# Own-row sums on VectorE, a new order on TensorE, mask 0 loaded ahead of batch 1, and the scores of batch 0 amid batch 1's dot products

## The chip, the cores and the metric

One Trainium2 chip runs the kernel on all 8 of its cores, each with its own slice of the work and no exchange between them. The metric is the device time in microseconds (us) of the slowest core. The engines of a core are called TensorE (PE in the profile), VectorE (DVE), ScalarE (ACT), GpSimd (POOL) and SyncE (SP, which here only starts DMA transfers).

## The reference

A graph attention layer followed by a mixture of dense experts, both with a residual:

```
x   : (8 batches, 1024 nodes, 128)     adj : (8, 1024, 1024) int32
n   = layernorm(x)
h   = n @ W.T
e   = leaky_relu((h @ a_left)[:, :, None] + (h @ a_right)[:, None, :], 0.2)
e   = where(adj == 0, -1e9, e)
x1  = x + softmax(e) @ h
n1  = layernorm(x1)
w   = softmax(mean(n1, over batches) @ Wr + br)             # (1024, 8 experts)
y_e = bn2(relu-chain of n1 through W1[e], W2[e]) @ Wo[e] + bo[e]
out = x1 + sum_e w[:, e] * y_e
```

## The kernel before

Each core owns 128 of the 1024 rows (nodes) of every batch. For attention it needs all 1024 nodes of a batch as columns, so it loads `x_t` (8 tiles of 128 x 128, 512 KB) and its 128 rows of the adjacency (`adj_t`, 512 KB) for each of 8 batches, its own rows once (`own`, 512 KB) and the weights (`w_raw`, 1.5 MB). All loads are issued in one hand-written order by SyncE.

The order of every engine is written out by hand; semaphores tie them together. For batch b:

- VectorE: `batch_stats` (4 instructions that give mean and variance of 8 tiles), `batch_variance`, then `node_sums` (8 dot products of a tile with `wr_b`: one score per node, before scaling).
- GpSimd: `rstd` (a power of -1/2 over 128 x 8 values), `node_scores` (the product r_kept = r_raw * rstd), `scaled` (xs = x * rstd, 128 x 1024 values). For batches 0 and 1 `node_scores` is VectorE's.
- TensorE: `row_scores` (8 transposes that spread r_kept along rows of two PSUM banks, then 2 matmuls that add the mask).
- ScalarE: `non_edges` (the mask from `adj_t`), `rising` (line 432, the rising part of the leaky relu, with the own-row score `l_col` as bias), `exponentials`, `copy_pT` (two copies of transposed probabilities out of PSUM), `copy_attT`.
- VectorE: `scores` (line 621: sum of both parts and the row maximum), `row_reciprocal`, `residual`.
- TensorE: `transpose_probs` (8), `attend` (8 matmuls in full precision, line 862), `project`, `keep_x1` (line 886).

The two score banks exist once, so `row_scores(b + 1)` waits for `scores(b)`. The loop on TensorE is, for stage s = 0 to 7: `row_scores(s + 1)`, `project(s - 1)`, `tokens` in stages 4 and 6, `transpose_probs(s)`, `attend(s)`, `keep_x1(s - 1)` in stages 1 to 4, `output_shifts` in stages 3 and 4. From the end of the last stage on TensorE runs the experts (lines 917 to 967), almost without a pause.

The own-row score of a batch (`l_raw`, one dot product with `wl_b` per batch) is computed on VectorE for batches 0 to 2 (`L_DVE = 3`). For batches 3 to 7 TensorE transposes five tiles of `own` (line 1005, behind `row_scores(0)`, where it waits for the load of `own`), ScalarE copies them to `ownT`, and TensorE multiplies them with `wl_col` in stage 1 (line 878). `keep_warm(n)` (line 842) issues n matmuls on constants whose results nobody reads.

Of the kernel before, what the change touches and what calls it, by code (L numbers as in the profile page):

```python
# [8 lines left out]
P = 128  # L9
# [22 lines left out]

L_DVE = 3


def gat_moe(nc, x_pairs, x_own, adj, smalls, weights, out):
# [14 lines left out]
    with ctx:  # L51
# [20 lines left out]
        Wc_views = sb("Wc_views", [P, 2 * D + 1])  # L72
        WcT, wl_b, wl_col = Wc_views[:, 0:D], Wc_views[:, D:2 * D], Wc_views[:, 2 * D:]
# [60 lines left out]
        ownT = a2[:, 0:2].rearrange("p a n -> p (a n)").rearrange("p (b n) -> p b n", n=P)  # L134
# [11 lines left out]
        l_ps = bank[:, 7, 3 * P:3 * P + B - L_DVE]  # L146
        meanT_ps, logits_ps = bank[:, 5, 2 * P:3 * P], bank[:, 5, 3 * P:3 * P + E]
        routeT_ps = bank[0:E, 5, 2 * P:3 * P]
        shift_T_ps, shift_ps = bank[:, 5, 3 * P:3 * P + E], bank[0:E, 4, 0:P]
# [25 lines left out]
        shift_T_psum = sem("shift_T_psum")  # L175
        shift_T_ready = sem("shift_T_ready")
# [108 lines left out]
        def _(sp):  # L285
# [13 lines left out]
            for i, part in enumerate((x_first_loaded, x_loaded[0])):  # L299
                pairs = slice(i * TP // 2, (i + 1) * TP // 2)  # L300
                sp.dma_start(x_t[:, 0].rearrange("p (t n) -> p t n", t=TP)[:, pairs],
                             x_pairs[0, :, pairs].rearrange("p t d e -> p t (d e)")).then_inc(part, 16)
                if i == 0:
                    sp.dma_start(small[:], smalls).then_inc(small_loaded, 16)
            load_x(1)
            load_adj(0)
# [18 lines left out]
        def _(pool):  # L325
# [7 lines left out]

            def rstd(b):
                pool.wait_ge(n_var_ready, b + 1)

                if b >= 3:
                    pool.wait_ge(r_ready, b - 2)
                    pool.wait_ge(l_ready, b - 2)
                tt(n_rstd[:, b % 3], n_var[:, b % 2], minus_half[:, 0:T], ALU.pow).then_inc(n_rstd_ready, 1)  # L340

            def node_scores(b):

                pool.wait_ge(n_rstd_ready, b + 1)
# [63 lines left out]
            rstd2(3)  # L408
            pool.wait_ge(wo_hi_ready, 1)
# [4 lines left out]
        def _(act):  # L414
# [77 lines left out]
            copy(Wc_views[:], bank[:, 4, 0:2 * D + 1]).then_inc(Wc_ready, 1)  # L492
# [68 lines left out]
        def _(dve):  # L561
# [13 lines left out]
            def batch_variance(b):  # L575
                dve.wait_ge(n_stats_ready, b + 1)
                if b >= 2:
                    dve.wait_ge(n_rstd_ready, b - 1)
                v.tensor_scalar(n_var[:, b % 2].rearrange("p (t e) -> p t e", e=2), n_stats[:, b % 2, :, 2:6:3], 1.0 / D, LN_EPS,  # L579
                                ALU.mult, ALU.add).then_inc(n_var_ready, 1)  # L580

# [12 lines left out]
            def own_sum(b):  # L594

                dot(b, 0, wl_b, xw_one[:], l_raw[:, b:b + 1]).then_inc(lw_ready, 1)

            def own_sums():

                dve.wait_ge(l_psum, 1)  # L600
                v.tensor_copy(l_raw[:, L_DVE:], l_ps).then_inc(lw_ready, 1)

            def own_score(b):
                dve.wait_ge(lw_ready, min(b, L_DVE) + 1)
                dve.wait_ge(n_rstd_ready, b + 1)
                if b >= 2:
                    dve.wait_ge(relu_ready, b - 1)
# [92 lines left out]
            def output_shifts():  # L700
                dve.wait_ge(shift_T_psum, 2)
                v.tensor_tensor(shift_T[:], shift_T_ps, bo_T, ALU.add).then_inc(shift_T_ready, 1)

# [34 lines left out]
            batch_variance(0)  # L738
# [9 lines left out]
            batch_variance(1)  # L748
            node_sums(1, range(1, T))
# [3 lines left out]
            scores(0)  # L753
            batch_stats(2)
            node_sums(2, range(1))
            batch_variance(2)
            node_sums(2, range(1, T))
            own_sum(2)
            for s in range(1, B):
# [5 lines left out]
                if s + 1 == L_DVE:  # L765
                    own_sums()
                if s + 1 < B:
                    own_score(s + 1)
                if s in (5, 7):
                    tokens_lo((s - 5) // 2)  # L770
                if s == 5:
                    output_shifts()
                if s + 2 < B:
                    batch_stats(s + 2, range(1, TP))
                    node_sums(s + 2, range(1))
                    batch_variance(s + 2)
                    node_sums(s + 2, range(1, 3))
                if s == B - 1:
# [42 lines left out]
        def _(pe):  # L821
# [32 lines left out]
            def attend(b):  # L854

                pe.wait_ge(xs_ready, b + 1)
                if b >= 1:
                    pe.wait_ge(attT_ready, b)
                for t in range(T):
# [5 lines left out]
            def project(b):  # L865
# [4 lines left out]
                if b == 4:  # L870
                    pe.wait_ge(shift_T_ready, 1)
                mm(att_ps, attT[:, b % 2], WcT, start=True, stop=True).then_inc(att_psum, 1)  # L872

            def own_rows():

                pe.wait_ge(ownT_ready, 1)
                for i in range(B - L_DVE):
                    last = mm(l_ps[:, i:i + 1], ownT[:, i], wl_col, start=True, stop=True)
                last.then_inc(l_psum, 1)

            def keep_x1(b):

                pe.wait_ge(x1_ready, b + 1)
                if b >= B // 2:
# [3 lines left out]
            def tokens(q):  # L888

                if q >= 1:  # L890
                    pe.wait_ge(xlo_ready, q)
                for b in (2 * q, 2 * q + 1):
# [86 lines left out]
            def output_shifts(part):  # L979
# [3 lines left out]
                pe.wait_ge(x1_ready, 3 + part)  # L983
                for e in range(part * E // 2, (part + 1) * E // 2):
# [9 lines left out]
            mm(bank[:, 4, D:2 * D], a_cols[:, 0:1].to_broadcast([P, P]), Wc[:], start=True, stop=True)  # L994
            mm(bank[:, 4, 2 * D:2 * D + 1], Wc[:], a_cols[:, 0:1], start=True, stop=True).then_inc(Wc_psum, 1)
# [8 lines left out]
            for i in range(B - L_DVE):  # L1004
# [47 lines left out]
            for tick in range(6, UNITS + 1):  # L1052
# [6 lines left out]
                if tick == 9:  # L1059

                    pe.wait_ge(rtb_ready, 2)
                    nc.tensor.transpose(shift_ps, shift_T[:], ident[:]).then_inc(shift_psum, 1)
# [41 lines left out]
```

## Time and profile before

| | |
|---|---|
| median of 3 runs | 107.5 us (106.64 to 107.62) |
| the profiled execution | 107.05 us |
| its span, first to last instruction, slowest core | 105.3 us (core 7) |
| spans of the 8 cores | 102.9 to 105.3 us |
| busy share on core 7 | PE 88%, DVE 70%, ACT 58%, POOL 44% |
| mean granted TensorE clock | 1.000 on cores 1, 2, 3, 5; 0.999 on core 4; 0.983 to 0.984 on cores 0, 6, 7 |

The difference between the profiled execution's time and its span, 1.75 us, lies outside the instructions. A granted clock of 1.00 means that TensorE had its full clock in that stretch, 0.50 half of it. The stretches after about 63 us are the experts; the stages of attention lie between 21 and 63 us; what lies ahead of 21 us is the start-up.

### The profile page before, as it was taken

To read this page: it belongs to the slowest core of one execution; us is meant where nothing else is said; L and a number is where in the kernel's file an instruction comes from. 1 tells how busy PE (TensorE), PEld (TensorE's weight loads), DVE (VectorE), ACT (ScalarE), POOL (GpSimd) and SP (SyncE) were. 2 spreads that over 40 slices of the span, in tenths; PEclk is the share of its full clock that TensorE was granted. 3 is DMA by queue.
4 is the path that set the end of the run, shared out by engine and by line. 5 is a ranking of instruction groups with operands and counts; after the bars stand their busy time and mean duration, and the time that the engine had idled before them with its cause. 6 is when DMAs were issued, how large, how long until landed. Compare 5 with 4: busy or idle time off the path is not lost.

```text
span 105.3 us, 1794 instructions; the slowest of 8 cores (102.9 to 105.3 us)
## 1 busy us (share of the span) xinstructions
PE 92.3 (88%) x540; PEld 73.9 (70%) x540; DVE 73.3 (70%) x289; ACT 61.5 (58%) x103; POOL 46.6 (44%) x52
## 2 busy tenths in 40 slices
PE   3559929969997979899798999999999999999990
PEld 3459909959996969699677896767555475766660
DVE  0189959758898999698918853252648777789870
ACT  4011778097969799695999856889720242322200
POOL 4099890853567786593998880650000000000000
PEclk9999997599999999999999999999999999999999
DMA  0989999999936465000000000000000000002002
GB/s 25 220 255 338 274 342 372 302 290 364 321 140 204 195 174 237 0 0 0 3 0 6 0 0 0 0 0 0 0 0 6 0 0 3 0 0 100 0 0 100
DMA packets 3321, 11.24 MB, mean 107 GB/s; under 512 B 368, under 2 KB 752, under 8 KB 3184
## 3 DMA queue, kind: packets, MB, share of 16 engines
q1 hardware_dynamic: 3312, 11.13, 33.0%
q8 instruction: 4, 0.07, 0.3%
q14 instruction: 5, 0.04, 0.1%
HBM read 10.61 MB, written 0.52 MB: 106 GB/s over the span
## 4 chain that ended last, share of the span: by engine, by line
PE 68%; DMA 11%; issue 8%; ACT 6%; SPq 3%; DVE 1%; ACTq 0%; DVEq 0%
PE bank L862 13%; PE bank L933 12%; DMA own<-x_own 11%; PE bank L831 6%; PE bank L940 5%; PE bank L917 4%; PE bank L919 4%; ACT probsT L416 4%; PE bank L918 4%; PE bank L837 3%; PE bank L842 2%; PE bank L947 2%; PE bank L944 2%; PE bank L945 2%; ACT slope_part L432 2%
## 5 line engine op out<-in xcount | busy, mean ns | idle before, releaser
L472 ACT ACTIVATE a<-bank,bn_t,bn_s 128x512 f32<-128x512 f32 x16 | 12.4, 777 | 16.6 <-PE bank L919 16.6
L862 PE MATMUL bank<-probsT,xs 128*128 128x128 f32 x128 | 16.1, 279 | 4.0 <-ACT probsT L416 4.0
L862 PEld LDWEIGHTS bank<-probsT,xs 128*128 128x128 f32 x128 | 15.0, 192 | 5.3 <-issue 4.1
L340 POOL TENSOR_TENSOR n_rstd<-n_var,minus_half 128x8 f32<-128x8 f32 x8 | 13.2, 1644 | 10.2 <-DVE n_var L579 10.2
L933 PE MATMUL bank<-a,w_raw 128*128 128x512 f32 x30 | 15.4, 595 | 0.0
L584 DVE CUSTOM_DVE_ANT_0 y_out<-x_t,wr_b 128x128 f32<-128x128 f32 x64 | 15.0, 283 | 0.3 <-ACT wr_b L490 0.3
L354 POOL TENSOR_TENSOR xs<-x_t,n_rstd 128x1024 f32<-128x1024 f32 x8 | 15.2, 1906 | 0.0
L571 DVE BATCH_NORM_STATS2 n_stats<-x_t 128x6 f32<-128x256 f32 x32 | 11.7, 413 | 4.9 <-DMA x_t<-x_pairs 4.9
L432 ACT ACTIVATE slope_part<-bank,l_col 128x1024 f32<-128x1024 f32 x8 | 8.9, 1116 | 7.5 <-PE bank L837 7.5
L621 DVE CUSTOM_DVE_ANT_0 score<-bank,slope_part 128x1024 f32<-128x1024 f32 x8 | 9.7, 1213 | 1.9 <-ACT slope_part L432 1.9
L917 PE MATMUL bank<-xT_hi,w_hi 128*128 128x512 f32 x16 | 10.5, 656 | 0.0
L842 PE MATMUL bank<-ident 128*128 128x128 f32 x44 | 8.8, 376 | 1.6 <-POOL ident L331 1.6
L441 ACT ACTIVATE probs<-score,neg_max 128x1024 f32<-128x1024 f32 x8 | 9.2, 1154 | 0.4 <-DVE neg_max L621 0.3
L842 PEld LDWEIGHTS bank<-ident 128*128 128x128 f32 x44 | 8.2, 283 | 1.6 <-POOL ident L331 1.6
L423 ACT ACTIVATE mask<-adj_t,big 128x1024 bf16<-128x1024 int32 x8 | 9.2, 1156 | 0.0
L831 PE MATMUL bank<-ident,r_kept 128*128 128x128 f32 x64 | 9.2, 291 | 0.0
L416 ACT ACTIVATE probsT<-bank 128x512 f32<-128x512 f32 x16 | 8.6, 596 | 0.0
L683 DVE SCALAR_TENSOR_TENSOR a_g<-bank,neg_t,route_b 128x512 f32<-128x512 f32 x9 | 6.7, 749 | 2.6 <-PE bank L933 1.9
L851 PE MATMUL bank<-ident,probs 128*128 128x128 f32 x64 | 8.3, 273 | 0.0
L831 PEld LDWEIGHTS bank<-ident,r_kept 128*128 128x128 f32 x64 | 8.1, 152 | 0.0
L633 DVE SCALAR_TENSOR_TENSOR x<-bank,row_rcp,own 128x128 f32<-128x128 f32 x8 | 2.8, 350 | 7.3 <-PE bank L872 6.5
L683 DVE SCALAR_TENSOR_TENSOR a_g<-a,neg_t,route_b 128x512 f32<-128x512 f32 x6 | 4.3, 750 | 4.9 <-PE bank L940 2.6
(131 smaller groups left out, 172.9 us busy)
## 6 DMA issues: line engine op xcount, KB each, us to landing
adj_t<-adj SPq DMA_DIRECT2D x8, 512.0 KB, 8.3
x_t<-x_pairs SPq DMA_DIRECT2D x7, 512.0 KB, 7.4
w_raw<-weights SPq DMA_DIRECT2D x1, 1536.0 KB, 17.5
x_t<-x_pairs SPq DMA_DIRECT2D x2, 256.0 KB, 4.4
own<-x_own SPq DMA_DIRECT2D x1, 512.0 KB, 11.5
out_T<-y_out SPq DMA_DIRECT2D x1, 256.0 KB, 2.1
out_T<-y_out SPq DMA_DIRECT2D x2, 128.0 KB, 2.0
small<-smalls SPq DMA_DIRECT2D x1, 117.0 KB, 4.1
```

Of the source, the lines that this page charges most:

```text
L340: tt(n_rstd[:, b % 3], n_var[:, b % 2], minus_half[:, 0:T], ALU.pow).then_inc(n_rstd_ready, 1)
L354: tt(xs[:, b % XS_SLOTS].rearrange("p (t e) d -> p t e d", e=2), pair_view(x_t[:, b % X_SLOTS]), n_rstd[:, b % 3].rearrange("p (t e) -> p ...
L416: return nc.scalar.activation(dst, src, ACT.Copy)
L432: nc.scalar.activation(slope_part[:, b % 2], rb, ACT.Relu, bias=l_col[:, b % 2:b % 2 + 1], scale=1.0 / KEEP).then_inc(relu_ready, 1)
L472: nc.scalar.activation(a1[:, k % A1_SLOTS], bank[:, k % 2], ACT.Relu, bias=bn_t[:, e:e + 1], scale=bn_s[:, e:e + 1]).then_inc(a1_ready, 1)
L571: last = v.bn_stats(n_stats[:, b % 2, t], x_t[:, b % X_SLOTS, t * 2 * D:(t + 1) * 2 * D])
L584: return v.tensor_tensor_reduce(products, pair_view(x_t[:, b % X_SLOTS])[:, t // 2, t % 2], weights, 1.0, 0.0, ALU.mult, ALU.add, out)
L831: mm(rb[:, t * P:(t + 1) * P], r_kept[:, b % 2, t:t + 1].to_broadcast([P, P]), ident[:], start=(t % 4 == 0), stop=False, is_transpose=True)
L842: mm(bank[:, 5, 0:P], ident[:], ident[:], start=True, stop=True)
L862: last = mm(attT_ps, xs[:, b % XS_SLOTS, t], probsT[:, b % 2, t * P:(t + 1) * P], start=(t == 0), stop=(t == T - 1))
L917: mm(bank[:, k % 2], w1_hi[:, cols], xT_hi[:, half(h)], start=True, stop=False)
L933: mm(bank[:, 2 + k % 2], w_raw[:, 1, e * P:(e + 1) * P], a1[:, k % A1_SLOTS], start=True, stop=True).then_inc(z2_ready, 1)
```

## The change

It does the following.

1. Own-row sums: all eight are dot products on VectorE. The five transposes of `own`, the two copies on ScalarE, the ten matrix passes of `own_rows`, `wl_col` and the copy `own_sums` are gone. `own_sum(s + 2)` stands in stage s behind the third dot product of `node_sums(s + 2)`.
2. The variance (a tensor_scalar of 128 x 8) goes from VectorE to GpSimd for all batches, ahead of `rstd`; the product that gives `l_col` goes from VectorE to GpSimd for batches 2 to 7.
3. TensorE's order: the 6 + 4 keep-warm matmuls around `second_scales` become 3 behind it; in stage 0 `transpose_probs(0)` stands ahead of `row_scores(1)`; `keep_x1`, `tokens` and `output_shifts` (now three parts in stages 3 to 5) stand between `transpose_probs` and `attend`.
4. The output shifts are copied out of PSUM by ScalarE in stage 6 and added to the bias by GpSimd late, instead of by VectorE in stage 5.
5. SyncE: the adjacency of batch 0 is issued ahead of `x_t` of batch 1, and the adjacency of batch 2 ahead of `own`.
6. VectorE: `scores(0)` stands behind the fourth of batch 1's eight dot products; before it stood behind `node_scores(1)`.

```diff
-            load_x(1)
             load_adj(0)
+            load_x(1)
             load_adj(1)
             load_x(2)
+            load_adj(2)
             sp.dma_start(own[:], x_own).then_inc(own_loaded, 16)
-            load_adj(2)
...
+            def variance(b):
+                pool.wait_ge(n_stats_ready, b + 1)
+                nc.gpsimd.tensor_scalar(n_var[:, b % 2]..., n_stats[:, b % 2, :, 2:6:3], D * LN_EPS, 1.0 / D,
+                                        ALU.add, ALU.mult).then_inc(n_var_ready, 1)
             def rstd(b):
+                variance(b)
...
+            def own_score(b):
+                pool.wait_ge(lw_ready, b + 1)
+                pool.wait_ge(relu_ready, b - 1)
+                tt(l_col[:, b % 2:b % 2 + 1], l_raw[:, b:b + 1], n_rstd[:, b % 3, 0:1], ALU.mult).then_inc(l_ready, 1)
...
                     node_scores(b)
+                    own_score(b)
                 scaled(b - 1)
...
-            act.wait_ge(ownT_psum, 1)
-            copy(ownT[:, 0:4].rearrange("p b n -> p (b n)"), bank[:, 6])
-            copy(ownT[:, 4:B - L_DVE].rearrange("p b n -> p (b n)"), bank[:, 7, 0:(B - L_DVE - 4) * P]).then_inc(ownT_ready, 1)
...
+                if s == 6:
+                    act.wait_ge(shift_T_psum, 3)
+                    copy(shift_T[:], shift_T_ps).then_inc(shift_T_psum_read, 1)
...
             node_sums(1, range(1))
-            batch_variance(1)
-            node_sums(1, range(1, T))
+            node_sums(1, range(1, 4))
+            scores(0)
+            node_sums(1, range(4, T))
             own_sum(1)
             own_score(1)
             node_scores(1)
-            scores(0)
             batch_stats(2)
...
-                if s + 1 == L_DVE:
-                    own_sums()
-                if s + 1 < B:
-                    own_score(s + 1)
...
-                if s == 5:
-                    output_shifts()
...
                     node_sums(s + 2, range(1))
-                    batch_variance(s + 2)
                     node_sums(s + 2, range(1, 3))
+                    own_sum(s + 2)
...
-            keep_warm(6)
             second_scales()
-            keep_warm(4)
+            keep_warm(3)
 
             row_scores(0)
-
-            pe.wait_ge(own_loaded, 16)
-            pe.wait_ge(s2_b_ready, 2)
-            for i in range(B - L_DVE):
-                last = nc.tensor.transpose(bank[:, 6 + i // 4, (i % 4) * P:(i % 4 + 1) * P], own[:, L_DVE + i], ident[:])
-            last.then_inc(ownT_psum, 1)
             keep_warm(7)
             for s in range(B):
+                if s == 0:
+                    transpose_probs(0)
                 if s + 1 < B:
                     row_scores(s + 1)
...
                     project(s - 1)
+                if s >= 1:
+                    transpose_probs(s)
                 if s in (4, 6):
                     tokens((s - 4) // 2)
-                transpose_probs(s)
-                if s == 1:
-                    own_rows()
+                if 2 <= s <= B // 2 + 1:
+                    keep_x1(s - 2)
+                if s in (3, 4, 5):
+                    output_shifts(s - 3)
...
                 attend(s)
-                if 1 <= s <= B // 2:
-                    keep_x1(s - 1)
-                if s in (3, 4):
-                    output_shifts(s - 3)
```

## Rows read from the trace of the kernel before

**Rows 1.** Chain that ended last, core 7, in order: start, us, what.

```profile
4.34 11.51 DMA own<-x_own
...
19.07 1.67 PE bank L831 x8
20.74 0.45 PE bank L837 x2
```

**Rows 2.** TensorE's wait for the own rows, timeline, core 4, then core 6.

```profile
14.46 0.77 PE L1005 MATMUL bank<-ident,own 128*128 128x128 f32 x5 [0.73 <-DMA own<-x_own]
```

```profile
15.27 0.87 PE L1005 MATMUL bank<-ident,own 128*128 128x128 f32 x5 [2.46 <-DMA own<-x_own]
```

**Rows 3.** Busy time of the engines, then PEclk, DMA share, GB/s, core 7.

```profile
17.00:21.00 4.00, 4.00 (x21) 3.75 (x21) 3.42 (x25) 1.58 (x4) 2.13 (x3) 0.57 0.99 327
```

**Rows 4.** Start-up, timeline of core 7: keep-warm, mask 0, relu 0, scores 0.

```profile
7.96 2.71 PE L842 MATMUL bank<-ident 128*128 128x128 f32 x12
...
12.12 1.15 ACT L423 ACTIVATE mask<-adj_t,big 128x1024 bf16<-128x1024 int32 x1
...
14.04 1.12 ACT L432 ACTIVATE slope_part<-bank,l_col 128x1024 f32<-128x1024 f32 x1 [0.77 <-PE bank L837]
...
15.89 1.21 DVE L621 CUSTOM_DVE_ANT_0 score<-bank,slope_part 128x1024 f32<-128x1024 f32 x1
```

**Rows 5.** Loads of core 7 issued at 2.10, 2.57 and 16.04 us.

```profile
x_t<-x_pairs SPq DMA_DIRECT2D x1, 512.0 KB, 6.4
adj_t<-adj SPq DMA_DIRECT2D x1, 512.0 KB, 7.8
...
x_t<-x_pairs SPq DMA_DIRECT2D x1, 512.0 KB, 10.8
```

**Rows 6.** Core 3's load issued at 2.57 us.

```profile
adj_t<-adj SPq DMA_DIRECT2D x1, 512.0 KB, 9.0
```

**Rows 7.** GpSimd's xs beside VectorE's r_kept of batch 1, and of batch 0.

```profile
9.48 0.17 DVE L614 TENSOR_TENSOR r_kept<-r_raw,n_rstd 128x8 f32<-128x8 f32 x1
...
14.04 1.90 POOL L354 TENSOR_TENSOR xs<-x_t,n_rstd 128x1024 f32<-128x1024 f32 x1
...
14.69 1.27 DVE L614 TENSOR_TENSOR r_kept<-r_raw,n_rstd 128x8 f32<-128x8 f32 x1 [0.31 <-issue]
```

**Rows 8.** Stages, TensorE, chain of core 7.

```profile
27.38 1.01 PE bank L878 x10
...
40.73 0.11 PE bank L886
40.84 0.79 PE bank L985 x8
```

**Rows 9.** Line 432 in stages 0, 4 and 6, timeline of core 7.

```profile
21.21 1.11 ACT L432 ACTIVATE slope_part<-bank,l_col 128x1024 f32<-128x1024 f32 x1 [2.63 <-PE bank L837]
...
43.03 1.12 ACT L432 ACTIVATE slope_part<-bank,l_col 128x1024 f32<-128x1024 f32 x1 [0.87 <-PE bank L837]
...
54.70 1.12 ACT L432 ACTIVATE slope_part<-bank,l_col 128x1024 f32<-128x1024 f32 x1
```

**Rows 10.** TensorE's wait ahead of attend, stage 2, core 7.

```profile
33.48 2.02 PE L862 MATMUL bank<-probsT,xs 128*128 128x128 f32 x16 [0.69 <-ACT probsT L416]
```

**Rows 11.** VectorE between the scores of batches 3, 5 and 6, core 7.

```profile
33.94 1.22 DVE L621 CUSTOM_DVE_ANT_0 score<-bank,slope_part 128x1024 f32<-128x1024 f32 x1
...
43.32 0.35 DVE L633 SCALAR_TENSOR_TENSOR x<-bank,row_rcp,own 128x128 f32<-128x128 f32 x1 [1.02 <-PE bank L872]
...
45.23 1.21 DVE L621 CUSTOM_DVE_ANT_0 score<-bank,slope_part 128x1024 f32<-128x1024 f32 x1
...
47.74 0.17 DVE L702 TENSOR_TENSOR shift_T<-bank,small 128x8 f32<-128x8 f32 x1 [0.44 <-PE bank L985]
...
51.10 1.21 DVE L621 CUSTOM_DVE_ANT_0 score<-bank,slope_part 128x1024 f32<-128x1024 f32 x1
```

More of the change, by code:

```diff
@@ L31 @@
 EARLY = 6
-L_DVE = 3
 def gat_moe(nc, x_pairs, x_own, adj, smalls, weights, out):
@@ L71, in gat_moe @@
         wr_b = sb("wr_b", [P, D])
-        Wc_views = sb("Wc_views", [P, 2 * D + 1])
-        WcT, wl_b, wl_col = Wc_views[:, 0:D], Wc_views[:, D:2 * D], Wc_views[:, 2 * D:]
+        Wc_views = sb("Wc_views", [P, 2 * D])
+        WcT, wl_b = Wc_views[:, 0:D], Wc_views[:, D:2 * D]
         w_raw = sb("w_raw", [P, 3, E * P])
@@ L175, in gat_moe @@
         shift_T_psum = sem("shift_T_psum")
+        shift_T_psum_read = sem("shift_T_psum_read")
         shift_T_ready = sem("shift_T_ready")
@@ L408, in _ @@
             rstd2(3)
+            pool.wait_ge(shift_T_psum_read, 1)
+            tt(shift_T[:], shift_T[:], bo_T, ALU.add).then_inc(shift_T_ready, 1)
             pool.wait_ge(wo_hi_ready, 1)
@@ L491, in _ @@
             act.wait_ge(Wc_psum, 1)
-            copy(Wc_views[:], bank[:, 4, 0:2 * D + 1]).then_inc(Wc_ready, 1)
+            copy(Wc_views[:], bank[:, 4, 0:2 * D]).then_inc(Wc_ready, 1)
             copy_s2(0)
@@ L587, in node_sums @@
             def node_sums(b, tiles):
+                if b >= 1:
+                    dve.wait_ge(r_raw_ready, b)
                 for t in tiles:
@@ L698, in split @@
                 v.tensor_tensor(a2_lo[:, k % 2], a2_g[:, k % G_SLOTS], a2_hi[:, k % 2].bitcast(F32), ALU.subtract).then_inc(g_lo_ready, 1)
-            def output_shifts():
-                dve.wait_ge(shift_T_psum, 2)
-                v.tensor_tensor(shift_T[:], shift_T_ps, bo_T, ALU.add).then_inc(shift_T_ready, 1)
             def last_gate():
@@ L858, in attend @@
                     pe.wait_ge(attT_ready, b)
+                if b == 6:
+                    pe.wait_ge(shift_T_psum_read, 1)
                 for t in range(T):
@@ L869, in project @@
                     pe.wait_ge(x1_ready, b)
-                if b == 4:
-                    pe.wait_ge(shift_T_ready, 1)
                 mm(att_ps, attT[:, b % 2], WcT, start=True, stop=True).then_inc(att_psum, 1)
-            def own_rows():
-                pe.wait_ge(ownT_ready, 1)
-                for i in range(B - L_DVE):
-                    last = mm(l_ps[:, i:i + 1], ownT[:, i], wl_col, start=True, stop=True)
-                last.then_inc(l_psum, 1)
             def keep_x1(b):
                 pe.wait_ge(x1_ready, b + 1)
+                if b == 0:
+                    pe.wait_ge(s2_b_ready, 1)
                 if b >= B // 2:
@@ L891, in tokens @@
                     pe.wait_ge(xlo_ready, q)
+                else:
+                    pe.wait_ge(s2_b_ready, 2)
                 for b in (2 * q, 2 * q + 1):
@@ L982, in output_shifts @@
                 pe.wait_ge(bn_step, 8)
-                pe.wait_ge(x1_ready, 3 + part)
-                for e in range(part * E // 2, (part + 1) * E // 2):
+                pe.wait_ge(attT_ready, 3 + part)
+                for e in range(3 * part, min(3 * part + 3, E)):
                     last = mm(shift_T_ps[:, e:e + 1], w_raw[:, 2, e * P:(e + 1) * P], bn_t[:, E + e:E + e + 1], start=True, stop=True)
@@ L993, in _ @@
             nc.tensor.transpose(bank[:, 4, 0:D], Wc[:], ident[:])
-            mm(bank[:, 4, D:2 * D], a_cols[:, 0:1].to_broadcast([P, P]), Wc[:], start=True, stop=True)
-            mm(bank[:, 4, 2 * D:2 * D + 1], Wc[:], a_cols[:, 0:1], start=True, stop=True).then_inc(Wc_psum, 1)
-            keep_warm(6)
+            mm(bank[:, 4, D:2 * D], a_cols[:, 0:1].to_broadcast([P, P]), Wc[:], start=True, stop=True).then_inc(Wc_psum, 1)
             second_scales()
-            keep_warm(4)
+            keep_warm(3)
             row_scores(0)
-            pe.wait_ge(own_loaded, 16)
-            pe.wait_ge(s2_b_ready, 2)
-            for i in range(B - L_DVE):
-                last = nc.tensor.transpose(bank[:, 6 + i // 4, (i % 4) * P:(i % 4 + 1) * P], own[:, L_DVE + i], ident[:])
-            last.then_inc(ownT_psum, 1)
             keep_warm(7)
             for s in range(B):
+                if s == 0:
+                    transpose_probs(0)
                 if s + 1 < B:
@@ L1061, in _ @@
                     pe.wait_ge(rtb_ready, 2)
+                    pe.wait_ge(shift_T_ready, 1)
                     nc.tensor.transpose(shift_ps, shift_T[:], ident[:]).then_inc(shift_psum, 1)
```

27 lines of the change are left out of this document (6 added, 21 removed).

## The prediction, as put on record before the result

> **What bounds the kernel now.** I read the spans and clocks of the cores first, then the chain of waits of the slowest core, then the timeline of each engine, and last the sizes and landing times of the loads. TensorE is busy for 88% of the span, and from about 58 us to the end the chain is TensorE alone; nothing there is changed. So the gain or loss is the time at which TensorE reaches the experts. Ahead of that there are two pieces.
>
> Start-up: the chain leads through the load of `own`, issued at 4.34 us and landed at 15.85, and only behind it through `row_scores(1)` and its mask, to 21.2 us [rows 1]. TensorE waits 0.73 us for it on core 4 and 2.46 us on core 6 [rows 2]. Behind that wait core 7 shows a granted clock of 0.57 over 4 us, which is 1.7 us of lost work (0.43 x 4), most of it at the lower level, 1.2 of 2.4 GHz [rows 3]. Every core that waited 1.9 us or more (0, 6 and 7) has such a stretch and those that waited 1.2 us or less have none. Line 432 of batch 1, which I take as the clock of the loop (t0), starts on core 7 at 21.21; it is 18.6 on core 4, and the spans differ by 2.4 us as well.
>
> Loop: from 21.21 to 54.70 there are six stages. A pure pass of TensorE round one stage is: mask ready, ScalarE's line 432 and first copy (1.77), attend (2.02), the next row scores and mask (1.32), in all 5.11 us.
>
> **Start-up after the change, on core 7.** The six keep-warm matmuls ahead of `second_scales` took 2.55 us [rows 4], so this starts at 7.7 instead of 10.5. Its 8 transposes run at the low clock (twice 0.87 us), so ScalarE ends the copies of the scales at 10.05. Mask 0 then runs from 10.05 and not 12.12 [rows 4]: its load landed at 10.4 (issued 2.57, 7.8 us) and now takes the slot that landed at 8.5 (2.10 and 6.4), so it hides [rows 5]. In return x of batch 1 lands at 10.4 on core 7 and at 11.6 on core 3, whose load of that slot took 9.0 [rows 6]; VectorE wants it at 9.95, so it waits 0.4 to 1.6 us. `keep_warm(3)` ends at 10.75, row scores and mask 0 at 12.1, line 432 of batch 0 starts at 12.15 instead of 14.04 [rows 4]. VectorE has done stats(1) by 11.8 and four dot products by 12.7, so `scores(0)` runs 13.25 to 14.4 instead of 15.89 to 17.1: 2.7 us earlier. exp(0) ends at 15.7, and `transpose_probs(0)` follows.
>
> **What then comes last is r_kept of batch 1.** GpSimd's chain for the batch-norm constants ended at 12.4 and is now later by variance(0), which I put at 0.2 (bounds 0.15 and 0.35, as the neighbouring small GpSimd operations take 0.20 to 0.34). variance(1) and the power take it to 14.5, then xs(0) runs 1.9 us, to 16.45. Before, r_kept(1) on VectorE took 1.27 us instead of 0.17, and ended exactly when xs(0) ended [rows 7]; this is so on all eight cores. It reads two tiles in SBUF, as the dot products do. No dot product of the trace lies beside an xs. The four dots left behind `scores(0)`, and own_sum(1), now do. Their cost is bounded by 0 (not held; they run in 0.22 us each and end at 15.5) and by being held until 16.45. I take held, since the nearest row is a held one. Then: 5 x 0.215, l_col 0.2, r_kept 0.15, so r_ready(1) at 17.9; not held it is 16.6, again with the end of xs(0). The Trainium skill, GPSIMD Engine Reference, 8. Key points, says that GpSimd shares its SBUF interfaces with VectorE and contends with instructions there that have two SBUF inputs; the row agrees for r_kept, and by that rule the dots are held too, which is the 17.9.
>
> `row_scores(1)` so starts at 17.9 instead of 19.07. TensorE has by then done keep_warm (to 13.65) and 0.87 us of transposes only: it idles more than on any core that lost its clock before, so I expect a low stretch on most cores. At the low clock row scores and mask take 1.75 + 0.8, and t0 is 20.4 (19.25 at the full clock). Against 21.21: **0.8 us gained**, bounds 0 (batch 1 late as on core 3, all at the low clock) and 1.9.
>
> **The loop.** (a) `own_rows` (1.01 us), each `keep_x1` (0.11) and `output_shifts` (twice 0.79) stand on the chain [rows 8]. TensorE idles 0.69 us ahead of attend in a stage without them [rows 10]; the new order puts keep_x1, tokens (0.22) and a third of the shifts (0.3) there: 0.63 at most, in stage 4. It just fits; if that cover were gone each would cost its length again. From line 432 of stage 0 to that of stage 4 it was 21.82 us [rows 9], and becomes 5.09 + 3 x 5.11 = 20.42: 1.40 gained (keep_x1 0.33, shifts 0.79, own_rows 0.22 of its 1.01, the slower transposes behind the shifts 0.06).
> (b) Then VectorE becomes the bound. Its work per stage changes by +0.215 (a dot) - 0.07 (variance) - 0.11 (l_col) = +0.035. From scores(3) to scores(5) it was 11.29 us, of which 1.02 waiting for TensorE [rows 11]; the work left is 10.27 + 0.07. scores(3) follows TensorE at t0 + 12.42 (5.09 + 5.11 + 2.22 for the residual, five dots and the x1 statistics; before 12.73). So scores(5) is at t0 + 22.76 (before 24.02), and scores(6), with 5.87 - 0.44 (the wait for the shifts) - 0.08 + 0.035 = 5.38, at 28.14 (before 29.89) [rows 11]. Of what TensorE's order frees in stage 5 (0.9), VectorE so takes back half.
> (c) Line 432 of stage 6 came 3.60 us behind scores(6), since ScalarE had first to finish mask 7 and two normalisations. With TensorE's stage 5 shorter, exp(6) starts 1.25 behind scores(6) instead of 1.79; the new copy of the shifts there costs 0.2 (between 0.1 and 0.3, the attT copy's 0.28). t0 + 31.4 against 33.49 [rows 9]: **2.1 us gained** over the loop, bounds 1.2 (VectorE later by another dot's length in four stages) and 2.7.
> (d) GpSimd per stage: variance 0.2, power 1.64, two products 0.4, xs 1.9, in stages 4 and 6 0.7 more: 4.9, just under the stage's 5.1 to 5.4. The l_col product is queued there ahead of xs; line 432 needs it 4 us later. What r_kept is late, row_scores feels only beyond 1.6 us. So nothing.
> (e) Loads. x of batch 4 waits for xs(0), so it is issued 0.5 later and lands at 27.3 (10.8 us behind its issue, in the queue behind the weights) [rows 5]. VectorE asks for it at t0 + 7.9, 28.3; hidden, but with t0 = 18 it would cost 1.3 us, which caps what the fast cores can win at about 0.6 beyond the others. `own` lands at 17.4, wanted at 25. The mask of batch 3 lands near 25.5, wanted at 27.5. The power of x1, the late shift_T addition and wo_lo on GpSimd are ahead of their readers by over 5 us.
>
> **Sum.** 0.8 + 2.1 = 2.9. The profiled execution took 107.05 (span 105.3 and 1.75 around it): 104.15. The median of the runs lies 0.45 above it, so 104.2 is, if anything, on the low side. A difference under 1% (1.1 us) can't be told from none here.
>
> **Rivals.** (1) The dots are not held by xs(0): r_ready(1) is 16.6, t0 at the low clock 19.6 and at the full one 17.9, where x of batch 4 takes 0.65 back: 103.4. For it: only r_kept is seen held, and a dot is another operation.
> (2) The long idle costs more clock. At t0 TensorE stands still again for 1.8 us, as its transposes are already done, so the low clock can cover attend(0) and row_scores(2) too. One more stretch costs up to 1.7 [rows 3], with part of it under VectorE's work: 105.3 to 105.9. A loop that gains only its 1.2 ends in the same place.
> (3) Slower than before. The same mechanism, at stages 0 and 1: it decides from 2.9 us of clock lost beyond the 1.7 of core 7, so two further low stretches (3.4), together with batch 1 late by 1.2: 107.05 - 2.9 + 3.4 + 1.2 = 108.7. For it: between 13.65 and 21 TensorE has only some 2.2 us of work on a core at the full clock. Against: from stage 1 on it idles 0.7 in 5.1, and at that share no core lost its clock.
> (4) The reordering does nothing, as VectorE's own chain is already the limit from stage 1 on and the start-up gives back its gain at r_kept(1): 106.6. Against: 2.3 us of waits for TensorE lie in VectorE's stages.
>
> **Chances.** Forecast 104.2: 0.42. Rival 1: 0.22. Rival 2: 0.18. Rival 4: 0.10. Rival 3: 0.08. Range 102.8 to 106.3: from rival 1 with the loop's upper bound to rival 2 with a later batch 1; it leaves out rivals 3 and 4. Faster by over 1% is the first three less a little, 0.79; within 1%, 0.12; slower, 0.09.
>
> **What the profile after would show.** Right: no wait for `own` on TensorE; mask 0 near 10.1, scores(0) near 13.3; an idle VectorE ahead of stats(1); a dot of line 584 that ends with xs(0), and r_kept(1) near 17.9; a low clock between 16 and 22 on most cores; TensorE's stages at 5.1 to 5.4; scores(5) and (6) reached with no wait for TensorE ahead of the residual; line 432 of stage 6 at about 51.8. Wrong: dots beside xs(0) at 0.215 each; low clock in attend(0) on the slowest core; stages of 5.8 or more; GpSimd's r_kept as the last wait of row_scores.

## The result, and the profile after

The kernel after the change takes 107.91 us (median of 20 runs, 107.11 to 109.37) against 107.56 for the kernel before (20 runs, 106.64 to 108.97). The ratio is 1.0099, 95% interval [1.0064, 1.0134]: slower by 1%. The forecast was 104.2 with a range of 102.8 to 106.3, so it is wrong. Medians, here and below, are of all executions of a kernel; ratios and their intervals leave out those in a slower state, which are over 1.5% above that kernel's fastest or have one half of the chip's cores (a die) over 1% behind the other at a lower clock.

The profiled execution took 108.58 us. Its cores show what differs:

```profile
core 0: 105.0 us, clock 0.967
core 1: 103.9 us, clock 0.980
core 2: 106.3 us, clock 0.952
core 3: 104.6 us, clock 0.981
core 4: 106.8 us, clock 0.952
core 5: 103.6 us, clock 0.983
core 6: 103.9 us, clock 0.981
core 7: 102.9 us, clock 0.980
```

Before, only the three cores that waited long for `own` had lost clock, and the slowest core's span was 105.3 us. Now all eight have, cores 2 and 4 two and a half times as much as most others. Which cores it hits changes from execution to execution, but it always hits some: in the 20 executions of the changed kernel only 15 of the 160 cores (eight in each) have a mean clock of 0.99 or more, one to five of the eight are at 0.952 or less, as cores 2 and 4 here, and in 19 of the 20 the slowest core is one of those. Of 360 cores of the kernel before, in the 45 executions beside the experiments, 254 have 0.99 or more. Every span below is of a profiled execution, and "relu(b)" stands for the ScalarE line that was 432 and is now 440.

The timeline of core 4, the slowest, TensorE alone (columns: start, duration, engine, line, tiles; in brackets the idle time before and its releaser). 816 and 822 are the row scores and mask (831 and 837 before), 836 the transposes of the probabilities, 849 attend (862 before):

```profile
16.40 1.09 PE L836 MATMUL bank<-ident,probs 128*128 128x128 f32 x8 [2.19 <-ACT probs L449]
18.53 1.77 PE L816 MATMUL bank<-ident,r_kept 128*128 128x128 f32 x8 [1.04 <-DVE r_kept L611]
20.52 0.63 PE L822 MATMUL bank<-mask,neg_ident 128*128 128x512 bf16 x1 [0.22 <-issue]
22.94 3.75 PE L849 MATMUL bank<-probsT,xs 128*128 128x128 f32 x16 [1.78 <-ACT probsT L424]
26.49 1.91 PE L816 MATMUL bank<-ident,r_kept 128*128 128x128 f32 x8
```

The wait for `own` of [rows 2] is gone. Three other idle times stand in its place, 2.19, 1.04 and 1.78 us, with short work between them; they are the same within 0.11 us on all eight cores. attend(0) then takes 3.75 us where a stage at the full clock takes 2.02 [rows 10]. The stretches of the same core (busy time of PE, weight load, VectorE, ScalarE and GpSimd, then the granted clock, DMA share and GB/s, as in [rows 3]) say why:

```profile
17.00:20.00 3.00, 1.96 (x13) 1.73 (x12) 2.69 (x17) 0.00 (x0) 0.12 (x1) 0.80 1.01 339
20.00:23.00 3.00, 0.99 (x4) 0.27 (x3) 2.38 (x17) 1.81 (x3) 2.84 (x5) 0.50 1.03 313
23.00:26.00 3.00, 3.00 (x14) 3.00 (x15) 2.81 (x15) 2.45 (x4) 2.10 (x3) 0.50 0.98 344
26.00:29.00 3.00, 3.00 (x14) 2.62 (x13) 0.00 (x0) 0.28 (x1) 1.08 (x1) 0.50 0.97 335
29.00:32.00 3.00, 2.31 (x20) 2.06 (x19) 2.48 (x14) 2.76 (x4) 0.93 (x3) 1.00 0.28 112
```

TensorE is at its lower level, 1.2 of 2.4 GHz, for some 10 us, among them 6 in which it is busy without a gap. Core 2 is like it. On core 0 the low stretch lasts 6.8 us, and on the other five 3.4, so that the clock is back ahead of attend(0); core 7, for one:

```profile
17.00:20.00 3.00, 2.61 (x10) 1.85 (x10) 2.84 (x18) 0.00 (x0) 1.18 (x2) 0.50 1.06 329
20.00:23.00 3.00, 1.22 (x10) 1.04 (x10) 2.18 (x11) 2.75 (x4) 2.92 (x4) 0.94 0.95 289
```

The clock of the loop, relu of batches 1, 2 and 7 on core 4, and below it, from core 7, relu of batches 1 and 2 (the wait in brackets is ScalarE's for the mask on TensorE):

```profile
21.19 1.11 ACT L440 ACTIVATE slope_part<-bank,l_col 128x1024 f32<-128x1024 f32 x1 [4.84 <-PE bank L822]
...
29.24 1.12 ACT L440 ACTIVATE slope_part<-bank,l_col 128x1024 f32<-128x1024 f32 x1 [2.23 <-PE bank L822]
```

```profile
20.25 1.11 ACT L440 ACTIVATE slope_part<-bank,l_col 128x1024 f32<-128x1024 f32 x1 [5.15 <-PE bank L822]
...
25.36 1.12 ACT L440 ACTIVATE slope_part<-bank,l_col 128x1024 f32<-128x1024 f32 x1 [0.69 <-PE bank L822]
```

The whole difference, slowest core against slowest core (7 before, 4 after):

| piece | before | after | difference |
|---|---|---|---|
| up to relu(1), t0 | 21.21 | 21.19 | 0.0 |
| relu(1) to relu(2) | 5.11 | 8.05 | +2.94 |
| relu(2) to relu(7) | 28.38 | 26.94 | -1.44 |
| relu(7), at 54.70 and 56.18, to the end | 50.6 | 50.6 | 0 |
| span | 105.3 | 106.8 | +1.5 |

So the change did shorten the loop, and a low clock in one stage of two cores took twice as much from it. That it is the clock, the first experiment shows.

### The profile page after: what moved, and what is told of

Same layout as the page of the kernel before. It is cut to its first block, busy times and chain, and to the rows that moved or that the text cites. A ratio compares the mean times of both kernels' runs of the same rounds, so it can differ in the third digit from the quotient of the medians.

```text
span 106.8 us, 1734 instructions; the slowest of 8 cores (102.9 to 106.8 us)
## 1 busy us (share of the span) xinstructions
PE 92.8 (87%) x505; PEld 73.2 (69%) x509; DVE 73.3 (69%) x283; ACT 61.1 (57%) x102; POOL 50.5 (47%) x67
## 4 chain that ended last, share of the span: by engine, by line
PE 73%; issue 7%; ACT 6%; DVE 5%; DMA 4%; POOL 2%; SPq 0%; ACTq 0%; DVEq 0%
PE bank L849 15%; PE bank L915 12%; PE bank L816 8%; PE bank L922 5%; PE bank L899 4%; DMA small<-smalls 4%; PE bank L901 3%; PE bank L900 3%; PE bank L822 3%; PE bank L836 3%; ACT probsT L424 3%; DVE y_out L584 2%; ACT slope_part L440 2%; PE bank L956 2%; PE bank L929 2%
## 5 line engine op out<-in xcount | busy, mean ns | idle before, releaser
L849 PE MATMUL bank<-probsT,xs 128*128 128x128 f32 x128 | 17.8, 298 | 3.7 <-ACT probsT L424 3.6
L849 PEld LDWEIGHTS bank<-probsT,xs 128*128 128x128 f32 x128 | 16.6, 209 | 5.4 <-issue 5.3
L584 DVE CUSTOM_DVE_ANT_0 y_out<-x_t,wr_b 128x128 f32<-128x128 f32 x64 | 16.4, 312 | 0.3 <-ACT wr_b L498 0.3
L578 DVE BATCH_NORM_STATS2 n_stats<-x_t 128x6 f32<-128x256 f32 x32 | 11.6, 413 | 4.5 <-DMA x_t<-x_pairs 4.3
L339 POOL TENSOR_TENSOR n_rstd<-n_var,minus_half 128x8 f32<-128x8 f32 x8 | 14.0, 1751 | 0.7
L816 PE MATMUL bank<-ident,r_kept 128*128 128x128 f32 x64 | 10.7, 322 | 1.1 <-DVE r_kept L611 1.0
L816 PEld LDWEIGHTS bank<-ident,r_kept 128*128 128x128 f32 x64 | 9.2, 167 | 1.7 <-DVE r_kept L611 1.3
L836 PEld LDWEIGHTS bank<-ident,probs 128*128 128x128 f32 x64 | 7.2, 142 | 2.4 <-ACT probs L449 2.4
L827 PE MATMUL bank<-ident 128*128 128x128 f32 x30 | 5.7, 357 | 1.6 <-POOL ident L324 1.6
```

Source lines behind the costliest of these rows:

```text
L578: last = v.bn_stats(n_stats[:, b % 2, t], x_t[:, b % X_SLOTS, t * 2 * D:(t + 1) * 2 * D])
L584: return v.tensor_tensor_reduce(products, pair_view(x_t[:, b % X_SLOTS])[:, t // 2, t % 2], weights, 1.0, 0.0, ALU.mult, ALU.add, out)
L816: mm(rb[:, t * P:(t + 1) * P], r_kept[:, b % 2, t:t + 1].to_broadcast([P, P]), ident[:], start=(t % 4 == 0), stop=False, is_transpose=True)
L836: last = nc.tensor.transpose(bank[:, 2 + h, t * P:(t + 1) * P], probs[:, b % 2, q * P:(q + 1) * P], ident[:])
L849: last = mm(attT_ps, xs[:, b % XS_SLOTS, t], probsT[:, b % 2, t * P:(t + 1) * P], start=(t == 0), stop=(t == T - 1))
```

## Experiments

Ratios are to the kernel before, run beside each.

**1. Keep-warm matmuls in all three idle times.** They fill a bank that is written afresh behind them, as those of the kernel do.

```diff
             row_scores(0)
-            keep_warm(7)
+            keep_warm(16)
...
                     transpose_probs(0)
+                    keep_warm(5)
...
+                if s == 0:
+                    keep_warm(7)
                 attend(s)
```

> The changed kernel with TensorE kept busy in stage 0: 16 keep-warm matmuls behind row_scores(0) instead of 7, 5 new ones between transpose_probs(0) and row_scores(1), 7 new ones ahead of attend(0). Theory 1 (the loss is the clock that TensorE loses while it idles between 14 and 23 us): no low clock behind 13 us on any core, line 440 of stage 0 near 19.9 us and of stage 1 near 25.1 us on every core (29.2 on the slowest of the changed kernel), slowest span 102.5 us, time near 104.3 us, 3% below the kernel before. Theory 2 (VectorE and the loads set stage 0 and 1, and the clock only shows it): the low clock goes away or not, and the time stays within 0.5 us of the changed kernel's 107.9.

Measured: 105.20 us, 0.9832 [0.9792, 0.9872]. Slowest core 3, span 103.3 (827 is keep-warm):

```profile
13.07 3.73 PE L827 MATMUL bank<-ident 128*128 128x128 f32 x32
16.99 1.09 PE L836 MATMUL bank<-ident,probs 128*128 128x128 f32 x8 [0.18 <-ACT probs L449]
17.92 1.28 PE L827 MATMUL bank<-ident 128*128 128x128 f32 x10
19.09 1.09 PE L816 MATMUL bank<-ident,r_kept 128*128 128x128 f32 x8
...
20.44 1.72 PE L827 MATMUL bank<-ident 128*128 128x128 f32 x14
22.39 2.02 PE L849 MATMUL bank<-probsT,xs 128*128 128x128 f32 x16 [0.22 <-ACT probsT L424]
```

Work that computes nothing takes 2.7 us off the kernel (1.0099 to 0.9832). The clock is 0.997 or more on all cores, in all six executions, row scores take 1.09 instead of 1.77, and the step from relu(1) to relu(2) is 5.11 us on every core. The clock was the cause of the loss.

**2. xs(0) held until r_kept(1).** The rival explanation of the late r_kept.

```diff
             rstd(1)
+            pool.wait_ge(r_ready, 2)
             scaled(0)
```

> The changed kernel with one wait more: GpSimd starts xs(0) only when r_kept(1) is written. Theory 1: the fifth dot product of batch 1 takes 0.28 us and not 1.94, r_kept(1) is written near 16.3 us instead of 18.4, row_scores(1) starts near 17.3, TensorE idles 1.2 us less, and most cores have one low stretch at most: 105.0 to 106.3 us. Theory 2 (r_kept(1) late is not what sets stage 0, or the hold moves on to the dots of batch 2): within 0.5 us of 107.9.

Measured: 105.92 us, 0.9862 [0.9791, 0.9932]. First VectorE in the changed kernel, then here, both core 4:

```profile
14.88 1.90 POOL L359 TENSOR_TENSOR xs<-x_t,n_rstd 128x1024 f32<-128x1024 f32 x1
...
14.99 1.94 DVE L584 CUSTOM_DVE_ANT_0 y_out<-x_t,wr_b 128x128 f32<-128x128 f32 x1
...
18.31 0.17 DVE L611 TENSOR_TENSOR r_kept<-r_raw,n_rstd 128x8 f32<-128x8 f32 x1 [0.27 <-issue]
```

```profile
15.77 0.29 DVE L585 CUSTOM_DVE_ANT_0 y_out<-x_t,wr_b 128x128 f32<-128x128 f32 x1
...
17.44 0.17 DVE L612 TENSOR_TENSOR r_kept<-r_raw,n_rstd 128x8 f32<-128x8 f32 x1 [0.28 <-issue]
...
18.84 0.91 DVE L585 CUSTOM_DVE_ANT_0 y_out<-x_t,wr_b 128x128 f32<-128x128 f32 x1
```

Without xs beside it a dot takes 0.29 us, with it 1.94, ending 0.15 us behind the end of xs; r_kept follows `scores(0)` by 2.8 us instead of 4.5. Held back, xs(0) catches the first dot of batch 2 instead (0.91), which nobody waits for. In this trace the clock came back on seven cores, with no filler. TensorE on core 4:

```profile
17.19 1.09 PE L837 MATMUL bank<-ident,probs 128*128 128x128 f32 x8 [2.19 <-ACT probs L450]
...
18.99 0.59 PE L823 MATMUL bank<-mask,neg_ident 128*128 128x512 bf16 x2
21.37 2.02 PE L850 MATMUL bank<-probsT,xs 128*128 128x128 f32 x16 [1.78 <-ACT probsT L425]
```

The idle times of 2.19 and 1.78 us are unchanged; only the middle one is gone, and 2.4 us of unbroken work stand between the two. But this trace is the best of its kind. Over the six executions 32 of 48 cores have a clock of 0.99 or more (15 of 160 in the changed kernel), and in three of them one or two cores are at 0.951 still. Two of these, at 107.25 and 107.31 us, are not in the ratio, which flatters the edit so far. So closing the middle idle time makes the loss rarer and does not end it: with it open nearly every core loses clock, and with all three filled none does. The price is a load: x of batch 4 needs the slot that xs(0) reads, and VectorE now waits for it:

```profile
29.43 0.43 DVE L579 BATCH_NORM_STATS2 n_stats<-x_t 128x6 f32<-128x256 f32 x1 [1.86 <-DMA x_t<-x_pairs]
```

**3. Both.** The edits of 1 and 2.

> Both edits of the two runs above together. Theory 1: full clock and r_kept(1) early: line 440 of stage 0 near 19.0 us or, where the keep-warm matmuls stand in the way, 19.9; 103.5 to 104.3 us, no worse than the filling alone. If the keep-warm matmuls (2.1, 1.2 and 1.6 us at the full clock) now delay row_scores(1), no better than the filling alone. Theory 2: 107.5 to 108.

Measured: 104.89 us, 0.9798 [0.9749, 0.9847], spans 101.7 to 103.0. The intervals of 1 and 3 overlap. r_kept(1) is ready at 17.09 on the slowest core, but the row scores start at 18.88, behind the five calls of filler, which end at 19.04 by their record: filler sized for the late r_kept stands ahead of the early one.

**4. scores(0) behind the dots of batch 1 again**, as in the kernel before.

```diff
             node_sums(1, range(1, 4))
-            scores(0)
             node_sums(1, range(4, T))
             own_sum(1)
             own_score(1)
             node_scores(1)
+            scores(0)
```

> The changed kernel with scores(0) back behind node_scores(1), all else as changed. Theory 1: r_kept(1) is held until xs(0) ends near 16.8, scores(0) runs 16.8 to 18.0, the transposes of batch 0 wait for it until 19.3, row_scores(1) follows at 20.2 to 21.6, TensorE idles 5 us at a stretch: 109 to 110.5 us, slower than the changed kernel. Theory 3 (moving scores(0) ahead of the last four dot products is itself what makes the changed kernel slow): faster than 107.9 by 1 us or more.

Measured: 110.67 us, 1.0247 [1.0134, 1.0359]; the ratio rests on two of the six executions, at 108.89 and 110.33, and the trace is of another, at 111.71. TensorE now idles 5.1 to 6.7 us in one piece ahead of the transposes, and no core of the 48 keeps its clock. On the slowest core, where it idles 5.6 us:

```profile
15.82 1.65 DVE L611 TENSOR_TENSOR r_kept<-r_raw,n_rstd 128x8 f32<-128x8 f32 x1
17.40 1.21 DVE L618 CUSTOM_DVE_ANT_0 score<-bank,slope_part 128x1024 f32<-128x1024 f32 x1
```

So the early `scores(0)` gains about 1.5%, with intervals that just touch: without it the change would be some 2.5% slower than the kernel before. It is not the culprit, although it brings the dots under xs(0).

**5. The kernel before, with keep-warm ahead of its wait for own.**

```diff
             row_scores(0)
+            keep_warm(9)
             pe.wait_ge(own_loaded, 16)
```

> The kernel before with 9 more keep-warm matmuls between row_scores(0) and the wait for own, which keep TensorE busy over its idle 1.9 us there. Theory 1 (clock): no low stretch behind 13 us, line 432 of stage 0 near 19.5 us on every core instead of 18.6 to 21.2, slowest span 103.6, time 105.4 to 106.0. With this kernel as the measure, the change and the filling together (105.2) would gain little. Theory 2: within 0.5 us of the kernel before.

Measured: 106.83 us, 0.9977 [0.9936, 1.0019]. All clocks are 0.997 or more, and still nothing is gained. On core 3, now the slowest:

```profile
15.49 2.17 PE L842 MATMUL bank<-ident 128*128 128x128 f32 x18
17.49 0.71 PE L1006 MATMUL bank<-ident,own 128*128 128x128 f32 x5
...
19.60 1.04 PE L831 MATMUL bank<-ident,r_kept 128*128 128x128 f32 x8
```

On this core `own` has landed at 15.9 (issued at 4.30, 11.6 us to landing), so the filler, which ends at 17.5, holds its transposes back for 1.6 us more than the load does, and the row scores start at 19.60. On core 7 of the kernel before, with its wait for `own`, they start at 18.86 by the timeline (19.07 in the chain of [rows 1]) but take 1.88 us at the low clock, and relu(1) starts at 21.21; here it is 21.11. My expectation took the clock for the whole of that core's delay; filling an idle time that varies from core to core only trades one slowest core for another.

**6. Filler ahead of attend(0) alone.** The third hunk of experiment 1.

> The changed kernel with only the 7 keep-warm matmuls ahead of attend(0). If the low clock in attend(0) and row_scores(2) is what made it slower than before, and the idle ahead of attend(0) is its cause: line 440 of stage 0 stays near 20 to 21.2 us, as the first two idle pieces stay, but the step from stage 0 to stage 1 is 5.1 us on nearly all cores instead of up to 8.0, and the time is 105.6 to 106.5 us. If the idle ahead of row_scores(1) alone brings the low stretches: as the changed kernel, 107.5 to 108.

Measured: 107.07 us, 1.0000 [0.9957, 1.0043]. relu(1) to relu(2) is 5.11 us on six cores and 5.80 and 6.12 on the others; relu(1) itself still starts at 19.3 to 21.4. The long low stretch is gone: but for one execution of 113.7 us no core is at 0.955 or less, while 11 of 96 keep 0.99 or more. So the fill of the last idle time is worth about 1.0% (the long low stretch), and of the first two 1.7% more (the low clock ahead of t0), if the two simply add up.

**7. Each own dot of the loop twice**, on top of experiment 1, in stages 1 to 5: the test of "then VectorE becomes the bound".

```diff
                     own_sum(s + 2)
+                    dot(s + 2, 0, wl_b, a2[:, (s + 2) % EARLY, 0:D], spare[:, s + 2:s + 3])
```

> The changed kernel with TensorE kept busy (as in the run of that name) and each own-row dot product of stages 1 to 5 done twice; the second result is not used. If VectorE is the bound of the loop from stage 3 on: 0.2 us more in each of stages 3 to 5, 0.4 to 0.9 us in all over the filled kernel's 105.2. If TensorE or ScalarE is the bound and VectorE has slack: no more than 0.2 us.

Measured: 105.32 us, 0.9847 [0.9803, 0.9891], 0.1 us above experiment 1. One more microsecond of VectorE's work, put ahead of the residuals, does not lengthen the loop: from relu(1) to relu(7) it is 32.03 to 32.16 us on seven cores in experiment 1 and 31.75 to 31.77 on six here (the others waited for a load). The gain sits in stage 4. Residual(3) on core 0, first in experiment 1, then here, with the scores of batches 5 and 6:

```profile
39.75 0.49 PE L857 MATMUL bank<-Wc_views,attT 128*128 128x128 f32 x2 [0.18 <-ACT attT L424]
...
40.72 0.35 DVE L630 SCALAR_TENSOR_TENSOR x<-bank,row_rcp,own 128x128 f32<-128x128 f32 x1 [0.71 <-PE bank L857]
```

```profile
40.92 0.49 PE L859 MATMUL bank<-Wc_views,attT 128*128 128x128 f32 x2
...
41.52 0.36 DVE L631 SCALAR_TENSOR_TENSOR x<-bank,row_rcp,own 128x128 f32<-128x128 f32 x1
...
43.43 1.22 DVE L619 CUSTOM_DVE_ANT_0 score<-bank,slope_part 128x1024 f32<-128x1024 f32 x1
...
48.92 1.21 DVE L619 CUSTOM_DVE_ANT_0 score<-bank,slope_part 128x1024 f32<-128x1024 f32 x1
```

Residual(3) starts 0.97 us behind the start of the projection when VectorE stands idle before it, and 0.60 when VectorE comes from another dot. Idleness alone is not the reason: on core 7 of the changed kernel residual(5) starts 0.60 us behind its projection after VectorE has stood idle for 2.17. The reason stays open. Nor does this run show slack everywhere on VectorE. In stages 1, 2 and 4 the added dot stands where VectorE waits ahead of the residual, and fills the wait. In stages 3 and 5 there is no wait, and the next scores come a dot's length later: scores(6) starts 5.49 us behind scores(5), against 5.28 in experiment 1. Relu(7) doesn't feel it: it follows relu(6) by 5.67 us in both, with ScalarE busy in between.

**8. x of batch 1 ahead of adj of batch 0 again**, on top of experiment 1.

```diff
-            load_adj(0)
             load_x(1)
+            load_adj(0)
             load_adj(1)
```

> The changed kernel with TensorE kept busy (as in the run of that name) and x of batch 1 issued ahead of the adjacency of batch 0, as before the change. If the new order of these two loads is worth something: VectorE does not wait for x of batch 1, but mask 0 starts 0.4 to 1.6 us later, so scores(0) and row_scores(1) come later by up to 1 us on the slow cores; 105.3 to 106.0 us. If the wait for x of batch 1, which the new order brings, costs as much as mask 0 gains: 105.2 as the filled kernel, or 0.3 us less.

Measured: 105.79 us, 0.9845 [0.9795, 0.9895], which can't be told from experiment 1. In the trace mask 0 waits up to 1.36 us for its load and relu(1) starts at 20.05 to 21.19 instead of 18.91 to 20.64, but the slowest spans are 103.8 and 103.3. If the new order gains anything, the spans put it at half a microsecond; the ratios leave that open.

**9 and 10. Two ways to have xs(0) late and x of batch 4 early.** Both have xs(0) held and less filler: one issues the weights behind x and adj of batch 4; the other has five x slots and loads x of batch 4 ahead of the weights.

```diff
-            sp.dma_start(w_raw[:]...)
             load_adj(3)
             for b in range(4, B):
                 load_x(b)
                 load_adj(b)
+                if b == 4:
+                    sp.dma_start(w_raw[:]...)
```

```diff
-X_SLOTS = 4
+X_SLOTS = 5
...
             load_x(3)
+            load_x(4)
```

> The changed kernel with xs(0) behind r_kept(1), 16 keep-warm matmuls behind row_scores(0), 7 ahead of attend(0), none between transpose_probs(0) and row_scores(1), and the weights issued behind x and the adjacency of batch 4. If the wait for x of batch 4 (up to 1.3 us in stage 2 where xs(0) is late) is what took back the earlier start: line 440 of stage 0 near 18.8 us, all stages up to the fourth at 5.1 us, time 103.5 to 104.3 us. If the order of the weights does no good, or the weights come late for the shifts of stage 3: 104.9 or more.

> A version put together from what the runs showed: the changed kernel with xs(0) behind r_kept(1), 16 keep-warm matmuls behind row_scores(0), 2 ahead of row_scores(1), 7 ahead of attend(0), and five slots for x, so that x of batch 4 is issued ahead of the weights and waits for nothing. If the late x of batch 4 was what took back the earlier start in the runs with xs(0) late: line 440 of stage 0 near 18.8 us, every step up to the fourth 5.1 us on every core, no low clock; 103.5 to 104.3 us, against 104.9 for both edits without it. If the loads only move the wait on to the next ones (mask 2, x of batch 3): 104.9 or more.

Measured: 104.77 us, 0.9811 [0.9744, 0.9879] and 105.32 us, 0.9790 [0.9744, 0.9836]. Neither is better than experiment 3. Relu(1) starts at 17.75 to 20.33 and 18.5 to 20.2, but the wait moved on, with the weights late to x of batch 5 (core 5, in an execution of 106.04 us), with five slots to the mask of batch 3 (core 1):

```profile
34.47 0.43 DVE L580 BATCH_NORM_STATS2 n_stats<-x_t 128x6 f32<-128x256 f32 x1 [2.20 <-DMA x_t<-x_pairs]
```

```profile
27.80 1.15 ACT L434 ACTIVATE mask<-adj_t,big 128x1024 bf16<-128x1024 int32 x1 [1.98 <-DMA adj_t<-adj]
```

In the changed kernel the DMA engines of core 4 have a busy share of 0.97 or more from 17 to 29 us (the stretches above), which fits: an earlier load is then another one's delay.

The version of experiment 3 is 2.0% faster than the kernel before and 3.0% faster than the changed one. 9 and 10 are level with it.

## Why the prediction was wrong, step by step

The profiled execution was forecast at 104.15 and took 108.58 us, 4.4 more. Three steps make that up: 2.94 is the clock behind t0, which the sum has at nothing; 0.8 is the gain at the start-up, which came out as 0.0; and 0.66 is missing in the loop.

**The start-up: "Against 21.21: 0.8 us gained".** It was made on core 7, and there the time held: relu(1) starts at 20.25, forecast 20.4. That is partly luck, since r_kept(1) came 0.7 us earlier than forecast (17.16, not 17.9) and relu(1) followed 3.1 us behind it and not 2.5. But the slowest core sets the time. Before, the five cores that lost no clock had relu(1) at 18.6 to 19.6; now they have it at 20.8 to 22.0. Two things did this. r_kept(1), held by xs(0), is now what `row_scores(1)` waits for, and it starts 0.3 to 1.4 us later than before. And these cores now lose their clock too, so that relu(1) starts 2.7 to 2.9 us behind the start of the row scores and not 1.5. Core 4 before (it has 18.53 after, and 18.63 became 21.19):

```profile
17.10 1.06 PE L831 MATMUL bank<-ident,r_kept 128*128 128x128 f32 x8 [0.32 <-DVE neg_max L621]
```

The low stretch that I expected "on most cores" was counted for core 7 alone, which had one already. On the slowest core the term is 0.0, the lower of its own bounds.

**The step that failed most, a term put at nothing: the clock behind t0.** The sum ends the low clock at t0 and gives no reason for it. On cores 2 and 4 it goes on over attend(0) and row_scores(2) and costs 2.9 us. This is the mechanism of rivals 2 and 3, with what I had written for it: TensorE stands still once more for 1.8 us at t0, as its transposes are done (measured 1.78). I gave the two together 0.26, and priced by the one stretch of core 7 in [rows 3]. Here it is 10 us long on two cores, and the 6 us in which TensorE is busy throughout cost half of themselves, 3.0. Rival 3's time came out (108.7 for the profiled execution, 108.58 measured), but by other terms, so the match is luck: 2.9 lost behind t0 instead of 3.4, batch 1 hardly late, and 1.4 gained instead of 2.9. Experiment 1 shows that the clock accounts for 2.7 us of the 3.7 between forecast and result.

**The loop term: 2.1 forecast, 1.44 measured.** (a) was right to 0.02: relu(1) to relu(5) takes 4 x 5.11 us, 20.44, against 20.42. Keep_x1, the tokens and the shifts hide ahead of attend; scores(3) is at t0 + 12.42 on core 7, as worked out. (b) was wrong in stage 4 and right in stage 5. VectorE was to have no wait for TensorE ahead of residual(3); it has one of 0.74. The projection that it waits for starts at 40.84, behind the copy of attT on ScalarE (line 424), which stands behind exp(4); that one starts at 39.37 behind two normalisations, though scores(4) ended at 38.83. ScalarE, then VectorE, on core 7:

```profile
40.50 0.28 ACT L424 ACTIVATE attT<-bank 128x128 f32<-128x128 f32 x1
...
41.81 0.35 DVE L630 SCALAR_TENSOR_TENSOR x<-bank,row_rcp,own 128x128 f32<-128x128 f32 x1 [0.74 <-PE bank L857]
...
43.73 1.22 DVE L618 CUSTOM_DVE_ANT_0 score<-bank,slope_part 128x1024 f32<-128x1024 f32 x1
...
49.01 1.21 DVE L618 CUSTOM_DVE_ANT_0 score<-bank,slope_part 128x1024 f32<-128x1024 f32 x1
```

The answer to [rows 11] on core 7: scores(5) at t0 + 23.48 (forecast 22.76) and scores(6) at 28.76 (28.14). The step from the one to the other is 5.28 us, forecast 5.38, and in it VectorE waits for nothing, as said. So the loss is all ahead of scores(5), in stage 4, and experiment 7 shows that there it is no shortage of VectorE's time. Of the 0.74 us, 0.37 is the late start behind the projection that experiment 7 leaves open. (c) has its time right and not the path: relu(7) comes 3.29 us behind scores(6), forecast 3.26, with the copy of the shifts at 0.18 (forecast 0.2). But ScalarE is busy without a gap already from relu(6), for the whole 5.67 us, and starts exp(6) 0.2 us after scores(6) has ended. In stage 5 it is ScalarE that sets the time, and scores(6) only just keeps up.

**Right:** a dot held to the end of xs(0), and by it r_kept(1) late: 17.16 on core 7 and 18.31 on core 4, forecast 17.9. For a dot experiment 2 shows this by taking xs away. The Trainium skill, GPSIMD Engine Reference, 8. Key points, says that GpSimd contends on its shared SBUF interfaces with VectorE instructions that have two SBUF inputs; the 1.94 us of the dot beside xs, against 0.29 without, agree with it. Mask 0 starts at 9.21 on core 7, for which 10.05 was forecast, and at 9.91 on core 4. x of batch 1 late by up to 1.35 us on cores 0 and 2 (0.4 to 1.6). GpSimd is no bound and `own` is not waited for. Relu(0) and scores(0) were forecast at 12.15 and 13.25 on core 7 and start at 11.44 and 12.59 there. On core 4 they start at 12.69 and 13.84; its row_scores(0) ran at the low clock for the most part (1.77 us, against 1.22 on core 7):

```profile
10.45 1.77 PE L816 MATMUL bank<-ident,r_kept 128*128 128x128 f32 x8
```

**Chances.** 0.09 for slower was too little. I had noted that TensorE would idle "more than on any core that lost its clock before" and still let the forecast rest on the one low stretch that the old trace happened to show. The pause of 1.8 us behind t0 was in the text as well, and it should have moved the likeliest case, not a rival of 0.18.

## What to carry to other kernels

A change that lets every other engine start earlier can leave TensorE with short work between several pauses, and then the lower clock reaches into the first long work behind them: count the pauses of the new schedule on every core, and price the low clock at half of each busy microsecond that may fall under it. Test it first, with keep-warm matmuls in each pause sized to end just before the awaited operand; but where the pause differs between cores, filler delays those that had none. An operation on one core's critical path says little if the other cores stand below it only because they escaped a loss that the change brings to all. And a loss that hits each core only now and then still sets the time of eight of them: 54 of 160 cores had a mean clock of 0.952 or less, and no execution was without one.

## What the runs showed of the hardware that was not expected

- In the traced execution the clock was lost on all eight cores with idle times of 2.19, 1.04 and 1.78 us, none of them longer than the one that core 6 had before, with 1.1 and 2.6 us of work between; over all executions 145 of 160 cores lost some. With the middle one closed, the other two unchanged, 16 of 48 did (experiment 2), and with all three filled none of 48 (experiment 1).
- Once lost, it stayed at the lower level for 3.4 us on five cores, 6.8 on one and 10 on two, 6 of these busy without a gap, though the work was the same in kind and order. What decides between them the traces don't show.
- A VectorE operation of 128 x 128 or of 128 x 8 elements that reads two SBUF tiles is not slowed in proportion beside GpSimd's xs but lasts until xs has ended: 1.94 instead of 0.28 us, 1.65 instead of 0.17. The prediction had counted on this; new is what is not held. Scores, with one operand in PSUM, and the batch-norm statistics, with one operand, take their 1.22 and 0.41 us beside an xs in the loop.
